# Expert feed-forward of a two-block network: first products in FP32 on 32-row groups of TensorE, in place of one 128-row product of split operands

## Chip, core and metric

The kernel runs on one core of one Trainium2 chip. The time is device microseconds (us) of one launch. TensorE (PE in the profile; PEld is its weight load), VectorE (DVE), ScalarE (ACT) and GpSimd (POOL) run their own instruction streams; SyncE (SP) issues most transfers. They wait for each other by semaphores.

## What is computed

The program computes two convolution-like blocks, each with a feed-forward block of experts. Only the last stage matters here, the second feed-forward. 6,272 tokens (32 images of 14x14) of 256 channels are cut into 8 heads of 32 channels; every head of every token goes through all 16 experts, of which 2 are kept:

```
t = h.reshape(bs * L_ * H, HD)                 # HD = 32
logits = t @ expert_emb
w = jax.nn.softmax(logits, axis=-1)
topw, topi = jax.lax.top_k(w, K)               # K = 2 of E = 16
hmid = jax.nn.gelu(jnp.einsum('td,edi->tei', t, W1) + b1, approximate=False)   # 32 -> 128
eo = jnp.einsum('tei,eio->teo', hmid, W2) + b2                                 # 128 -> 32
...
out = comb.reshape(bs, L_, d)
return out @ Wo + bo
```

The "first product" is the one with `W1`: it contracts over 32 values only. The second contracts over 128.

## The kernel before

Everything ahead of this stage is untouched by the change. The stage has a short setup block and a main block.

**Units and slots.** The tokens are worked off in 49 units `w` (256 tokens x 4 heads, 1,024 columns of head vectors; the last one is 128 tokens x 8 heads). Each unit meets 16 experts, in 4 groups `g` of 4 experts; 49 x 4 = 196 groups. The main block runs over slots `k`: in slot `k` TensorE makes the first products of the four experts of group `k` and the second products of group `k - 1`. An expert of a unit has the running number `m = 4k + e`, from 0 to 783.

**TensorE's order in a slot** is written out by hand: `first(4k)`, then what `EXTRAS` has for the slot (`fold`: sum of the four experts' partial results; `last`: the product with `Wo`; `route`: transposes of router weights, L2040), `first(4k+1)`, `first(4k+2)`, then `second(k-1, 0)` and `second(k-1, 1)`, then `first(4k+3)`. So four `first` stand in a row between one pair of `second` and the next.

**Buffers.** `first(m)` writes 128 x 1,024 values to `psA[m % 3]` (two PSUM banks, one for each half `b` of the columns), and waits for `Q["gel"] >= m - 2`: ScalarE must have finished expert `m - 3`. ScalarE applies Gelu to each `psA` (L2238) and writes `hid`, eight deep. `second(g, b)` (L2192) puts its four experts side by side in the four column groups of the array, 128x32 each, into one of two `psY` buffers, and waits until all four Gelus of group `g` are done. VectorE weighs the result with the router's gates (L2259, `weigh`), into `gacc` for the first group of a unit and into `gsum` for the other three; GpSimd adds `gsum` to `gacc` (L2171).

**The first product before.** Operands are FP32R ("reduced", one pass on TensorE). The 32 contracted rows stand four times in the 128 partitions: `w1_r` holds rounded weights in rows 0 to 31 and 64 to 95 and what rounding left in the other two quarters; `x_r` holds rounded tokens in rows 0 to 63 and the rest of them in rows 64 to 127. One 128-row product adds the four partial products. `stk` (profile name `xv`) holds the FP32 tokens, read from `hs_d` four times by `heads_load`; GpSimd's `split` makes `x_r` of it, once for each unit (L2155 rounds, L2157 subtracts). VectorE makes `w1_r` once in the setup block (L2109, L2113).

**Router.** Gates are made in 16 parts (T = 16 chunks of 392 tokens), by 16 VectorE steps for each part (`route`, L2004 to L2027), two in a slot, behind that slot's `weigh` on VectorE. The last two steps (i = 14 and 15, L2025 and L2027) of a part stand three slots before its gates are needed; one slot later TensorE transposes the result (L2040), VectorE copies it (L2048) and SyncE stores it (L2054). Fifteen parts are made in the main block, one in the setup block.

Of the kernel before, what the change touches and what calls it, by code (L numbers as in the profile page):

```python
# [81 lines left out]
def build(nc, x, c1T, c2T, c3T, invts, lut1, lut2, lut3, bn1, bn2, bn3, routerT, w_moe,  # L82
          se_w1T, se_b1, se_w2T, se_b2, se_wgT, se_bg, wm, bm, emb, w1, b1, w2, b2, wo, bo, out):
    with ExitStack() as ctx:
# [1817 lines left out]
        NG = 4 * NU  # L1902
        NB = 2
        PARTS = [(c * UT, min(UT, NTOK - c * UT)) for c in range(-(-NTOK // UT))]
        w1_s = BIG[:, 0:NE * HID].rearrange("p (e i) -> p e i", e=NE)
        hid = BIG[:, 0:16 * BLK].rearrange("p (m c) -> p m c", m=8)
        gacc = BIG[:, 16 * BLK:20 * BLK].rearrange("p (a c) -> p a c", a=2)
        gsum = BIG[:, 20 * BLK:24 * BLK].rearrange("p (a c) -> p a c", a=2)
# [1 line left out]
        fin = BIG[:, 30 * BLK:30 * BLK + 2 * UT].rearrange("p (a c) -> p a c", a=2)  # L1910
        stk = xv[:].rearrange("p a u h c -> p (a u h c)")[:, 0:4 * BLK].rearrange("p (a c) -> p a c", a=2)
        comb = ex[:].rearrange("p h c -> p (h c)")[:, 0:2 * UT].rearrange("p (a c) -> p a c", a=2)
        w1_r = sb("w1_r", [128, NE, HID], F32R)
        w2_s = sb("w2_s", [HID, NE, HD])
        b1_s = sb("b1_s", [HID, NE])
        b2_s = sb("b2_s", [128, 4])
        wo_s = sb("wo_s", [128, 2, C])
        bo_s = sb("bo_s", [128, 2])
        foldm = sb("fold", [128, HD])
        x_r = sb("x_r", [128, 2, NB * BLK], F32R)  # L1920
        Q = {k: sem(f"q_{k}") for k in ("w", "set", "hi", "lo", "mm1", "gel", "put", "got", "acc", "rt")}
        q_wst = sem("q_wst")
        q_ex = [sem(f"q_ex{a}") for a in range(2)]
        q_stk = [sem(f"q_stk{a}") for a in range(2)]
# [130 lines left out]

        def heads_load(eng, w):

            wait(eng, Q["lo"], w - 1)
            tok, n, head, heads = UNITS[w]
            for r in range(4):  # L2060
                eng.dma_start(stk[32 * r:32 * r + 32, w % 2, 0:heads * n].rearrange("p (q c) -> p q c", q=heads),
                              hs_d.ap()[32 * head:32 * (head + heads), tok:tok + n].rearrange(
                                  "(q p) c -> p q c", q=heads)).then_inc(q_stk[w % 2], 16)
# [10 lines left out]
        with nc.Block() as block:  # L2074
            @block.sync
            def _(eng):
                route_load(eng, 0)
                for q in range(4):
                    eng.dma_start(w1_s[32 * q:32 * q + 32], w1).then_inc(Q["w"], 16)
                eng.dma_start(w2_s[:], w2).then_inc(Q["w"], 16)  # L2080
                eng.dma_start(b1_s[:], b1).then_inc(Q["w"], 16)
                eng.dma_start(b2_s[:], b2).then_inc(Q["w"], 16)
                eng.dma_start(wo_s[:], wo.rearrange("(h p) e -> p h e", p=128)).then_inc(Q["w"], 16)
                eng.dma_start(bo_s[:], bo).then_inc(Q["w"], 16)
                eng.wait_ge(Q["w"], 9 * 16)
                route_store(eng, 0, 0)
                eng.wait_ge(q_wst, stored_gates(1))

            @block.tensor
            def _(eng):  # L2090
                route_pe(eng, 0, 0)

            @block.gpsimd
            def _(eng):
                eng.iota(rev_i[:], pattern=[[-1, NE]], base=NE, channel_multiplier=0).then_inc(Q["set"], 1)
                eng.wait_ge(Q["set"], 1)
                eng.tensor_copy(rev16[:], rev_i[:]).then_inc(Q["set"], 1)
                eng.wait_ge(Q["set"], 2)
                eng.memset(foldm[:], 0.0).then_inc(Q["set"], 1)
                for r in range(4):  # L2100
                    eng.wait_ge(Q["set"], r + 3)

                    eng.affine_select(out=foldm[:], in_=foldm[:], compare_op=ALU.not_equal, fill=1.0,
                                      base=-32 * r, pattern=[[-1, HD]], channel_multiplier=1).then_inc(Q["set"], 1)

            @block.vector
            def _(eng):
                eng.wait_ge(Q["w"], 9 * 16)
                eng.tensor_copy(w1_r[:], w1_s[:]).then_inc(Q["hi"], 1)  # L2109
                eng.wait_ge(Q["hi"], 1)  # L2110
                for row in (32, 96):
                    rows = slice(row, row + 32)
                    eng.tensor_tensor(w1_r[rows], w1_s[rows], w1_r[rows].bitcast(F32), ALU.subtract)  # L2113
                eng.wait_ge(Q["set"], 2)
                route(eng, 0, range(RT2))
                route_copy(eng, 0, 0)

            @block.scalar
            def _(eng):
                eng.preload_act_table_set("gelu_and_others")  # L2120

        with nc.Block() as block:
# [24 lines left out]

            @block.gpsimd
            def _(eng):
                def split(w):  # L2150

                    wait(eng, q_stk[w % 2], (w // 2 + 1) * 64)

                    wait(eng, Q["mm1"], 16 * (w - 1))
                    eng.tensor_copy(x_r[:, w % 2], stk[:, w % 2]).then_inc(Q["hi"], 1)  # L2155
                    wait(eng, Q["hi"], w + 2)
                    eng.tensor_tensor(x_r[64:128, w % 2], stk[64:128, w % 2], x_r[64:128, w % 2].bitcast(F32),  # L2157
                                      ALU.subtract).then_inc(Q["lo"], 1)

                    wait(eng, Q["lo"], w + 1)  # L2160

                split(0)
                for w in range(NU):
                    if w + 1 < NU:
                        split(w + 1)
                    for g in range(1, 4):
                        a = 3 * w + g - 1

                        wait(eng, Q["got"], done_group(4 * w + g))
                        wait(eng, Q["acc"], a)  # L2170
                        eng.tensor_tensor(gacc[:, w % 2], gacc[:, w % 2], gsum[:, a % 2], ALU.add).then_inc(Q["acc"], 1)  # L2171

            @block.tensor
            def _(eng):
                def first(m):
                    w = m // 16
                    if m % 16 == 0:
                        wait(eng, Q["lo"], w + 1)

                    wait(eng, Q["gel"], m - 2)  # L2180
                    for b in range(NB):
                        mm = eng.matmul(psA[m % 3][:, b * BLK:(b + 1) * BLK], w1_r[:, m % 16],  # L2182
                                        x_r[:, w % 2, b * BLK:(b + 1) * BLK], start=True, stop=True)
                    mm.then_inc(Q["mm1"], 1)

                def second(g, b):
                    use = BLOCK_USE[g, b]
                    wait(eng, Q["gel"], 4 * g + 4)

                    wait(eng, Q["got"], use - 1)  # L2190
                    for e in range(4):
                        mm = eng.matmul(psY[use % 2][32 * e:32 * e + 32, :], w2_s[:, g % 4 * 4 + e],  # L2192
                                        hid[:, (4 * g + e) % 8, b * BLK:(b + 1) * BLK], start=True, stop=True,
                                        tile_position=(0, 32 * e))
                    mm.then_inc(Q["put"], 1)

                def fold(w, use):
                    tok, n, head, heads = UNITS[w]

                    wait(eng, Q["acc"], 3 * w + 3)  # L2200
                    wait(eng, Q["got"], use - 1)
                    for q in range(heads):
                        mm = eng.matmul(psY[use % 2][q % 4 * 32:q % 4 * 32 + 32, q // 4 * n:(q // 4 + 1) * n], foldm[:],  # L2203
                                        gacc[:, w % 2, q * n:(q + 1) * n], start=True, stop=True,
                                        tile_position=(0, q % 4 * 32))
                    mm.then_inc(Q["put"], 1)

                def last(c, m_, use):
                    n = PARTS[c][1]

                    wait(eng, Q["got"], max(use - 1, EXTRA_USE["fold", 4 * min(2 * c + 1, NU - 1) + 6] + 1))
                    for h in range(2):
                        mm = eng.matmul(psY[use % 2][:, 0:n], wo_s[:, h, m_ * 128:(m_ + 1) * 128], comb[:, h, 0:n],  # L2213
                                        start=(h == 0), stop=(h == 1))
                    mm.then_inc(Q["put"], 1)

                for k in range(SLOTS):
                    for e in range(4):
                        if k < NG:
                            first(4 * k + e)  # L2220
                        if e == 0 and "fold" in EXTRAS[k]:
                            fold(FOLD[k], EXTRA_USE["fold", k])
                        if e == 0 and "last" in EXTRAS[k]:
                            last(*LAST[k], EXTRA_USE["last", k])
                        if e == 0 and "route" in EXTRAS[k]:
                            route_pe(eng, ROUTE[k], EXTRA_USE["route", k])
                        if e == 2 and 0 < k <= NG:
                            for b in range(NB):
                                second(k - 1, b)
# [110 lines left out]
```

## Time and profile before

| | us |
|---|---|
| median of 3 runs | 2679.44 (2677.61 to 2683.54) |
| the profiled execution | 2666.76 |
| its span, first to last instruction | 2665.0 |
| first Gelu of the last stage starts | 1659.56 |
| last Gelu starts | 2652.53 |

The profile is of one execution, which was 0.5% under the median; differences are worked out on it. "Busy" of TensorE adds the time in which at least one matmul is under way, and matmuls overlap; "PEclk" is the granted clock as a share of 2.4 GHz. In timelines, instructions of one line that follow each other are merged: start, time until the last of them ends, and their count. An FP32 matmul leaves two records, an FP32R matmul one.

### The profile page before, as it was taken

What the parts mean: (1) busy time and instruction counts of PE and PEld (TensorE: products, weight loads), DVE (VectorE), ACT (ScalarE), POOL (GpSimd) and SP (SyncE); (2) the same over time, 40 slices, a digit from 0 to 9 for tenths busy, and PEclk for the clock granted to TensorE, in tenths of its full rate; (3) what the DMA queues carried; (4) which work ended last, traced back from release to release, by engine and by line L of the source; (5) the groups of instructions that cost most, each with busy time, mean ns of one, the idle gap of its engine ahead of it and who ended that gap; (6) DMA issues with size and microseconds to landing.
All of it is one profiled execution on the core that took longest, in us unless ns stands there. A gap on an engine that the chain in (4) does not pass through costs nothing. (4 is left out here: it accounts for less than half of the span.)

```text
span 2665.0 us, 36717 instructions
## 1 busy us (share of the span) xinstructions
PE 2113.5 (79%) x12844; PEld 1169.9 (44%) x12845; DVE 1414.4 (53%) x2158; ACT 1291.9 (48%) x1634; POOL 982.1 (37%) x725
## 2 busy tenths in 40 slices
PE   2899549999696873777488882899998989899998
PEld 0444235555354652665255551344443434344344
DVE  3566324554456762222255643585857666675843
ACT  0444302222253330111134431888887878888787
POOL 4332121110102664000644201555555545555554
PEclk7899858999797665999588985999999989999999
DMA  1100112220514432555222113555554646555554
GB/s 29 31 26 20 37 47 59 60 60 26 201 65 133 129 108 73 173 173 161 70 72 76 61 46 85 132 140 142 149 143 129 162 111 163 134 146 151 134 138 113
DMA packets 217335, 273.69 MB, mean 103 GB/s; under 512 B 50374, under 2 KB 173846, under 8 KB 217046
## 3 DMA queue, kind: packets, MB, share of 16 engines
q1 hardware_dynamic: 186934, 228.54, 31.5%
q0 software_dynamic: 12288, 25.72, 3.2%
q10 hardware_dynamic: 17952, 17.31, 1.8%
q8 instruction: 98, 1.61, 0.3%
q14 instruction: 63, 0.52, 0.1%
HBM read 202.58 MB, written 68.83 MB: 102 GB/s over the span
## 5 line engine op out<-in xcount | busy, mean ns | idle before, releaser
L2238 ACT ACTIVATE BIG<-psA,b_s 128x1024 f32<-128x1024 f32 x784 | 811.5, 1115 | 227.5 <-PE psA L2182 227.5
L2182 PE MATMUL psA<-x_r,w_r 128*128 128x512 f32 x1568 | 482.7, 430 | 45.8 <-ACT BIG L2238 28.2
L2171 POOL TENSOR_TENSOR BIG<-BIG 128x1024 f32<-128x1024 f32 x147 | 367.2, 2498 | 387.3 <-DVE BIG L2259 187.1
L2259 DVE SCALAR_TENSOR_TENSOR BIG<-psY,b_s,BIG 128x512 f32<-128x512 f32 x392 | 289.0, 747 | 301.7 <-PE psY L2192 282.3
L2182 PEld LDWEIGHTS psA<-x_r,w_r 128*128 128x128 f32 x1568 | 273.9, 192 | 312.1 <-ACT BIG L2238 225.7
L2192 PE MATMUL psY<-BIG,w_s 128*32 128x512 f32 x3136 | 398.7, 622 | 11.7 <-DVE BIG L2275 7.3
L2192 PEld LDWEIGHTS psY<-BIG,w_s 128*32 128x32 f32 x3136 | 82.0, 111 | 218.2 <-issue 130.4
L1143 POOL DMA_INDIRECT xg_d<-xnb,SLOT x128 | 136.8, 1069 | 105.4 <-issue 80.9
L666 DVE TENSOR_REDUCE b_nm<-psN 112x32 f32<-112x512 f32 x128 | 83.1, 686 | 159.9 <-PE psN L574 159.4
L1577 POOL DMA_INDIRECT gath<-yg_d,SLOT x128 | 125.5, 980 | 112.6 <-DVE yn L1586 75.7
L1476 PE MATMUL ps<-BIG,xv 128*128 x528 | 132.2, 394 | 39.2 <-ACT xv L1487 29.3
L523 POOL CAST b_pat_r<-BIG 72x3584 fp32r<-72x3584 f32 x16 | 50.8, 3174 | 239.2 <-PE psN L574 203.2
L666 DVE TENSOR_REDUCE a_nm<-psN 98x32 f32<-98x512 f32 x128 | 82.4, 686 | 93.5 <-PE psN L565 93.3
L1487 ACT ACTIVATE xv<-ps 128x512 f32<-128x512 f32 x66 | 39.4, 597 | 188.8 <-PE ps L1465 188.8
L1476 PEld LDWEIGHTS ps<-BIG,xv 128*128 128x128 f32 x528 | 95.7, 191 | 65.0 <-issue 54.4
L2157 POOL TENSOR_TENSOR x_r<-xv,x_r 64x1024 fp32r<-64x1024 f32 x49 | 118.4, 2416 | 3.9
L542 PE MATMUL ps<-BIG,b_wb 72*128 72x392 f32 x256 | 101.1, 541 | 4.0 <-DVE xv L672 4.0
L2155 POOL CAST x_r<-xv 128x1024 fp32r<-128x1024 f32 x49 | 58.4, 1192 | 109.0 <-DMA xv<-hs_d 109.0
L701 ACT ACTIVATE b_exs<-ps 128x1568 f32<-128x1568 f32 x32 | 47.3, 1477 | 104.7 <-PE ps L547 104.7
L574 PE MATMUL psN<-b_wb_r,b_pat_r 73*112 73x128 f32 x512 | 70.5, 284 | 26.7 <-POOL b_pat_r L523 25.9
L574 PEld LDWEIGHTS psN<-b_wb_r,b_pat_r 73*112 73x112 f32 x512 | 60.9, 193 | 47.3 <-POOL b_pat_r L523 26.2
L1571 POOL MEMSET embd<- 128x64 f32 x1 | 0.2, 157 | 211.8 <-POOLq L1448 211.8
(370 smaller groups left out, 3375.3 us busy)
## 6 DMA issues: line engine op xcount, KB each, us to landing
BIG<-wt_d SPq DMA_DIRECT2D x784, 128.0 KB, 2.8
xv<-hs_d SPq DMA_DIRECT2D x196, 128.0 KB, 3.1
xg_d<-ex SPq DMA_DIRECT2D x64, 264.0 KB, 3.8
xv<-xg_d SPq DMA_DIRECT2D x66, 256.0 KB, 2.9
BIG<-ypad_d SPq DMA_DIRECT2D x288, 56.0 KB
xv<-x SPq DMA_DIRECT2D x64, 196.0 KB, 2.6
yg_d<-ex ACTq DMA_DIRECT2D x33, 256.0 KB, 3.2
yg_d<-sq ACTq DMA_DIRECT2D x33, 256.0 KB, 3.2
```

Of the source, the lines that this page charges most:

```text
L542: eng.matmul(ps4[:, i, 0:CH], w_, src, start=True, stop=False)
L574: mm = eng.matmul(psN[0:SR, bank, g * 128:(g + 1) * 128], pat_r[0:KR, bank * 4 + g, sub * SR:(sub + 1) * SR], wb_r[:, bank * 4 + g], start ...
L666: eng.tensor_reduce(dst, src, AX.X, ALU.max, negate=True).then_inc(S["max"], 1)
L1143: eng.indirect_dma_start(xg_d.ap(), bass.IndirectOffsetOnAxis(ap=SLOT[:, t * NSUB + s, j:j + 1], axis=0), xnb[:, t % XB, s], None).then_in ...
L1476: m = eng.matmul(psZ[:, u, r * C:(r + 1) * C], xt[:, u, r, h * 128:(h + 1) * 128], w_moe_s[:, bass.ds(e * (2 * C) + h * C, C)], start=(h = ...
L1577: eng.indirect_dma_start(gath[:, c % GB, 2 * s + j], None, yg_d.ap(), bass.IndirectOffsetOnAxis(ap=SLOT[:, c * NSUB + s, j:j + 1], axis=0) ...
L2157: eng.tensor_tensor(x_r[64:128, w % 2], stk[64:128, w % 2], x_r[64:128, w % 2].bitcast(F32), ALU.subtract).then_inc(Q["lo"], 1)
L2171: eng.tensor_tensor(gacc[:, w % 2], gacc[:, w % 2], gsum[:, a % 2], ALU.add).then_inc(Q["acc"], 1)
L2182: mm = eng.matmul(psA[m % 3][:, b * BLK:(b + 1) * BLK], w1_r[:, m % 16], x_r[:, w % 2, b * BLK:(b + 1) * BLK], start=True, stop=True)
L2192: mm = eng.matmul(psY[use % 2][32 * e:32 * e + 32, :], w2_s[:, g % 4 * 4 + e], hid[:, (4 * g + e) % 8, b * BLK:(b + 1) * BLK], start=True, ...
L2238: eng.activation(hid[:, m % 8], psA[m % 3][:], ACT.Gelu, bias=b1_s[:, m % 16:m % 16 + 1]).then_inc(Q["gel"], 1)
L2259: eng.scalar_tensor_tensor(out=dst, in0=psY[use % 2][:], scalar=b2_s[:, g % 4:g % 4 + 1], in1=wb[:, g % 3, b * BLK:(b + 1) * BLK], op0=ALU ...
```

## The change

The first product reads FP32 weights and tokens directly. Each product uses 32 rows of the array only: expert `m` with column half `b` takes row group `2 * (m % 2) + b`, so the two halves of one expert stand in two row groups and the next expert in the other two. `w1_s` gets a buffer of its own. `w1_r`, `x_r`, VectorE's preparation of the weights, GpSimd's `split` and the semaphores `hi` and `lo` are gone; TensorE waits for the transfer of the tokens (`q_stk`), and the transfer of unit `w`'s tokens waits for the first products of unit `w - 2` (in the code, of count `16 * (w - 1)`).

```diff
-        w1_s = BIG[:, 0:NE * HID].rearrange("p (e i) -> p e i", e=NE)
...
-        w1_r = sb("w1_r", [128, NE, HID], F32R)
+        w1_s = sb("w1_s", [128, NE, HID])
...
-        x_r = sb("x_r", [128, 2, NB * BLK], F32R)
...
         def heads_load(eng, w):
 
-            wait(eng, Q["lo"], w - 1)
+            wait(eng, Q["mm1"], 16 * (w - 1))
...
                 eng.wait_ge(Q["w"], 9 * 16)
-                eng.tensor_copy(w1_r[:], w1_s[:]).then_inc(Q["hi"], 1)
-                eng.wait_ge(Q["hi"], 1)
-                for row in (32, 96):
-                    rows = slice(row, row + 32)
-                    eng.tensor_tensor(w1_r[rows], w1_s[rows], w1_r[rows].bitcast(F32), ALU.subtract)
...
-                def split(w):
-
-                    wait(eng, q_stk[w % 2], (w // 2 + 1) * 64)
-
-                    wait(eng, Q["mm1"], 16 * (w - 1))
-                    eng.tensor_copy(x_r[:, w % 2], stk[:, w % 2]).then_inc(Q["hi"], 1)
-                    wait(eng, Q["hi"], w + 2)
-                    eng.tensor_tensor(x_r[64:128, w % 2], stk[64:128, w % 2], x_r[64:128, w % 2].bitcast(F32),
-                                      ALU.subtract).then_inc(Q["lo"], 1)
...
                 def first(m):
                     w = m // 16
                     if m % 16 == 0:
-                        wait(eng, Q["lo"], w + 1)
+                        wait(eng, q_stk[w % 2], (w // 2 + 1) * 64)
 
                     wait(eng, Q["gel"], m - 2)
                     for b in range(NB):
-                        mm = eng.matmul(psA[m % 3][:, b * BLK:(b + 1) * BLK], w1_r[:, m % 16],
-                                        x_r[:, w % 2, b * BLK:(b + 1) * BLK], start=True, stop=True)
+                        p = 32 * (2 * (m % 2) + b)
+                        mm = eng.matmul(psA[m % 3][:, b * BLK:(b + 1) * BLK], w1_s[p:p + 32, m % 16],
+                                        stk[p:p + 32, w % 2, b * BLK:(b + 1) * BLK], start=True, stop=True)
                     mm.then_inc(Q["mm1"], 1)
```

TensorE's program before, two slots in the middle of the stage (`psA` rows are first products, `psY` rows second products, a fold or a `last`; the names are buffers):

```order
L2192 MATMUL psY0<-BIG,w2_s 32x512 x4
L2192 MATMUL psY1<-BIG,w2_s 32x512 x4
L2182 MATMUL psA0<-x_r,w1_r 128x512 x2
L2182 MATMUL psA1<-x_r,w1_r 128x512 x2
L2182 MATMUL psA2<-x_r,w1_r 128x512 x2
L2182 MATMUL psA0<-x_r,w1_r 128x512 x2
L2192 MATMUL psY0<-BIG,w2_s 32x512 x4
```

And now, the same place:

```order
L2171 MATMUL psY0<-BIG,w2_s 32x512 x4
L2171 MATMUL psY1<-BIG,w2_s 32x512 x4
L2161 MATMUL psA0<-xv,w1_s 128x512 x2
L2161 MATMUL psA1<-xv,w1_s 128x512 x2
L2161 MATMUL psA2<-xv,w1_s 128x512 x2
L2161 MATMUL psA0<-xv,w1_s 128x512 x2
L2171 MATMUL psY0<-BIG,w2_s 32x512 x4
```

Nothing has moved on TensorE: the same instructions in the same order, with other operands (the line numbers are 21 lower).

GpSimd's program before, in the main block:

```order
L2155 CAST x_r<-xv 128x1024
L2157 TENSOR_TENSOR x_r<-xv,x_r 64x1024
L2171 TENSOR_TENSOR BIG<-BIG 128x1024 x3
L2155 CAST x_r<-xv 128x1024
L2157 TENSOR_TENSOR x_r<-xv,x_r 64x1024
L2171 TENSOR_TENSOR BIG<-BIG 128x1024 x3
```

And now, with the end of the setup block ahead of it:

```order
L2097 MEMSET fold 128x32
L2101 AFFINE_SELECT fold<-fold 128x32 x4
L2072 UNCONDITIONAL_BRANCH
L2141 UNCONDITIONAL_BRANCH
L2149 TENSOR_TENSOR BIG<-BIG 128x1024 x147
```

The two instructions a unit that made `x_r` are gone; the 147 additions stay.

## Rows read from the trace of the kernel before

**Rows 1.** Last stage: length; busy PE, PEld, DVE, ACT, POOL; clock; DMA; GB/s

```profile
1659.00:2655.00 996.00, 909.64 (x5336) 405.31 (x5338) 638.66 (x742) 811.55 (x784) 537.51 (x242) 0.97 0.54 141
```

**Rows 2.** Costliest groups, last stage: count, busy us, mean ns, idle before and releasers

```profile
L2238 ACT ACTIVATE BIG<-psA,b_s 128x1024 f32<-128x1024 f32 x784 | 811.5, 1115 | 227.5 <-PE psA L2182 227.5
L2182 PE MATMUL psA<-x_r,w_r 128*128 128x512 f32 x1568 | 482.7, 430 | 45.8 <-ACT BIG L2238 28.2 <-POOL x_r L2157 17.6
```

**Rows 3.** Timeline of one plain slot: start us, us, engine and line, idle and releaser

```profile
2103.71 4.13 ACT L2238 ACTIVATE BIG<-psA,b_s 128x1024 f32<-128x1024 f32 x4 [0.33 <-PE psA L2182]
...
2104.88 0.73 PE L2182 MATMUL psA<-x_r,w_r 128*128 128x512 f32 x2 [0.29 <-ACT BIG L2238]
2105.54 1.92 PE L2192 MATMUL psY<-BIG,w_s 128*32 128x512 f32 x16
...
2107.39 1.19 PE L2182 MATMUL psA<-x_r,w_r 128*128 128x512 f32 x4
2108.16 1.12 ACT L2238 ACTIVATE BIG<-psA,b_s 128x1024 f32<-128x1024 f32 x1 [0.32 <-PE psA L2182]
```

**Rows 4.** The Gelu's line: count, ns min/median/max, first and last start

```profile
L2238 ACT ACTIVATE BIG<-psA,b_s x784: 1104/1115/1153, 1659.6 to 2652.5; 128x1024 f32<-128x1024 f32 x196
```

**Rows 5.** PE's timeline: four FP32 products on four 32-row groups, 392 and 196 columns

```profile
203.53 0.94 PE L588 MATMUL ps<-a_rzb,b_sel 32*128 32x392 f32 x8
...
755.88 0.61 PE L962 MATMUL ps<-c_rzb,b_sel 32*128 32x196 f32 x8
```

**Rows 6.** Timeline around one transpose of router weights

```profile
2174.34 1.92 PE L2192 MATMUL psY<-BIG,w_s 128*32 128x512 f32 x16
...
2175.94 1.40 DVE L2259 SCALAR_TENSOR_TENSOR BIG<-psY,b_s,BIG 128x512 f32<-128x512 f32 x2
...
2176.99 2.36 POOL L2157 TENSOR_TENSOR x_r<-xv,x_r 64x1024 fp32r<-64x1024 f32 x1
2177.26 2.64 DVE L2025 TENSOR_TENSOR rt<-rt 98x512 f32<-98x512 f32 x1
2177.33 0.64 PE L2203 MATMUL psY<-BIG,fold 128*32 128x256 f32 x8
...
2179.93 0.69 DVE L2027 TENSOR_TENSOR rt<-rt,rs 98x512 f32<-98x512 f32 x1
...
2180.68 0.92 PE L2040 MATMUL psY<-ident,rt 98*128 98x98 f32 x4 [2.71 <-DVE rt L2027]
...
2183.28 3.64 PE L2192 MATMUL psY<-BIG,w_s 128*32 128x512 f32 x16
```

**Rows 7.** Windows of PE right behind that transpose (busy, clock, DMA)

```profile
2181.00:2188.00 7.00, 7.00 (x29) 0.57 0.06 11
```

**Rows 8.** DVE and PE around another transpose of router weights

```profile
2011.22 0.68 DVE L2025 TENSOR_TENSOR rt<-rt 98x512 f32<-98x512 f32 x1
...
2014.71 0.56 PE L2040 MATMUL psY<-ident,rt 98*128 98x98 f32 x4 [2.77 <-DVE rt L2027]
```

**Rows 9.** Timeline of a slot with router steps and a `last`

```profile
1994.45 1.07 PE L2192 MATMUL psY<-BIG,w_s 128*32 128x512 f32 x8 [0.42 <-DVE ex L2268]
...
1996.46 2.39 POOL L2171 TENSOR_TENSOR BIG<-BIG 128x1024 f32<-128x1024 f32 x1 [3.04 <-issue]
...
1996.96 2.44 DVE L2008 TENSOR_TENSOR rt<-rt,rs 98x512 f32<-98x512 f32 x1
...
1999.94 1.07 PE L2192 MATMUL psY<-BIG,w_s 128*32 128x512 f32 x8 [0.51 <-DVE BIG L2275]
```

**Rows 10.** Setup and start of the stage: DVE's preparation, POOL's first `split`

```profile
1622.68 1.23 DVE L2109 CAST w_r<-BIG 128x2048 fp32r<-128x2048 f32 x1 [13.87 <-DMA bo_s<-bo]
1623.95 4.58 DVE L2113 TENSOR_TENSOR w_r<-BIG,w_r 32x2048 fp32r<-32x2048 f32 x2
...
1654.78 1.04 POOL L2155 CAST x_r<-xv 128x1024 fp32r<-128x1024 f32 x1 [39.46 <-DMA xv<-hs_d]
1655.91 2.34 POOL L2157 TENSOR_TENSOR x_r<-xv,x_r 64x1024 fp32r<-64x1024 f32 x1
```

More of the change, by code:

```diff
@@ L1919, in build @@
         foldm = sb("fold", [128, HD])
-        x_r = sb("x_r", [128, 2, NB * BLK], F32R)
-        Q = {k: sem(f"q_{k}") for k in ("w", "set", "hi", "lo", "mm1", "gel", "put", "got", "acc", "rt")}
+        Q = {k: sem(f"q_{k}") for k in ("w", "set", "mm1", "gel", "put", "got", "acc", "rt")}
         q_wst = sem("q_wst")
@@ L2149, in _ @@
             def _(eng):
-                def split(w):
-                    wait(eng, q_stk[w % 2], (w // 2 + 1) * 64)
-                    wait(eng, Q["mm1"], 16 * (w - 1))
-                    eng.tensor_copy(x_r[:, w % 2], stk[:, w % 2]).then_inc(Q["hi"], 1)
-                    wait(eng, Q["hi"], w + 2)
-                    eng.tensor_tensor(x_r[64:128, w % 2], stk[64:128, w % 2], x_r[64:128, w % 2].bitcast(F32),
-                                      ALU.subtract).then_inc(Q["lo"], 1)
-                    wait(eng, Q["lo"], w + 1)
-                split(0)
                 for w in range(NU):
-                    if w + 1 < NU:
-                        split(w + 1)
                     for g in range(1, 4):
@@ L2177, in first @@
                     if m % 16 == 0:
-                        wait(eng, Q["lo"], w + 1)
+                        wait(eng, q_stk[w % 2], (w // 2 + 1) * 64)
                     wait(eng, Q["gel"], m - 2)
                     for b in range(NB):
-                        mm = eng.matmul(psA[m % 3][:, b * BLK:(b + 1) * BLK], w1_r[:, m % 16],
-                                        x_r[:, w % 2, b * BLK:(b + 1) * BLK], start=True, stop=True)
+                        p = 32 * (2 * (m % 2) + b)
+                        mm = eng.matmul(psA[m % 3][:, b * BLK:(b + 1) * BLK], w1_s[p:p + 32, m % 16],
+                                        stk[p:p + 32, w % 2, b * BLK:(b + 1) * BLK], start=True, stop=True)
                     mm.then_inc(Q["mm1"], 1)
```

## Prediction

> **What bounds the kernel now.** I read the busy times by engine first, then the groups of instructions, then the timeline of single slots. Over the last stage's 996 us TensorE is busy for 910, ScalarE for 812 at a granted clock of 0.97 [rows 1]. That alone doesn't say who sets the pace. The groups do: ScalarE's Gelu stands idle for 227.5 us and what ends the idle time is always the first product; the first product in turn waits for the Gelu [rows 2]. TensorE and ScalarE wait for each other in a loop, and the timeline shows the loop [rows 3]. Four Gelus run from 2103.71. When the first of them ends (1.12 us) its `psA` is free, and the third `first` of the slot starts at 2104.88. It takes 0.73. Both `second` start at 2105.54 and take 1.92. The next `first` starts at 2107.39, and the Gelu that waits for it at 2108.16. Added up: 1.17 until the freed buffer is used, 0.73 for a `first` that runs alone, 1.92 for two `second`, 0.77 from the next `first` to its Gelu, less two overlaps of 0.07 where an instruction is started before the last one ends: 4.45 us for a slot. All of it is latency on the loop; four Gelus alone would need 4.13.
>
> From ScalarE's timeline I took the start of every fourth Gelu, so of each slot's first: between the first and the last start in [rows 4] lie 196 slots with 195 such distances, 989 us in all, and the last slot's other three Gelus. They fall into three kinds. **Plain:** 153 slots, 696.1 us: 100 at 4.45, 21 with a fold at 4.68, 32 with a `last` at 4.77. **Mixed:** 27 slots of 5.1 to 6.1, 147.3 us together, where VectorE's router steps are late. **Long:** 15 slots, those of the router's transposes, 145.9 us, 9.73 on average.
>
> **The price of the new first product.** FP32 on four 32-row groups is in the trace of before [rows 5]: four products of 392 columns take 0.94 us, four of 196 columns 0.61. Each product has two records, so the eight records of four products take about two records' time: the four groups run side by side. The slope is 0.33 / 196 = 1.68 ns a column; at 512 columns four products take 0.94 + 120 x 0.00168 = 1.14 us. Two products (one expert) on two groups take the same 1.14, against 0.73 now, where the FP32R pair needs one pass. So one `first` alone grows by 0.41. Could it cost less? Not below the 0.94 of 392 columns; not above 1.9, four records of some 0.4 behind each other plus start.
>
> **A plain slot.** Two places of the loop change. The `first` that waits for the freed buffer runs alone: 0.73 becomes 1.14. Behind `second`, two experts are ready, on four different groups, and take 1.14 together; the Gelu waits for the earlier one, which ends with it: 0.77 becomes 1.14 + 0.04 = 1.18. The slot is 4.45 + 0.41 + 0.41 = 5.27. The other two `first` of a slot are covered: the third in the row takes 0.86 more (two records at 0.43), and its Gelu is due only 2.0 after the slot's first. A fold or a `last` stands where TensorE would now wait for the buffer: it runs in that gap, and its 0.23 or 0.32 goes. I take 5.27 for all 153: 806.3, so **+110 us**.
>
> **Mixed slots.** Here VectorE is the late one. GpSimd's addition holds off VectorE's instructions with two SBUF inputs: L2008 takes 2.44 beside an addition that ends at 1998.85, and the second half of `second` starts only at 1999.94, 0.51 late [rows 9]. The pair of `second` ended at 1995.52 in the slot ahead and at 2001.01 in this one, 5.49 apart. The same VectorE chain stays, the additions too (they are not part of what is removed), and a TensorE loop of 5.27 fits inside 5.49. So **0 us**, between -5 and +10.
>
> **Long slots.** Three things stand in a line [rows 6]. `second` ends at 2176.26, `weigh` at 2177.34 (1.08 later). Then L2025 takes 2.64, beside GpSimd's L2157, which `split` issues just then; L2027 takes 0.69; TensorE, done with its fold at 2177.97, waits 2.71 for them. After that wait the granted clock is 0.57 in the window, so for part of it 1.2 GHz [rows 7], and `second` takes 3.64 instead of 1.92. The next `second` ends at 2186.92, 10.66 after the last. With `split` gone, GpSimd has nothing to do in this slot: the weigh before it is of a unit's first group, which has no addition. In one slot where L2025 met no subtraction it took 0.68, and the four transposes 0.56 [rows 8]. So now: weigh 1.08, L2025 0.68, L2027 0.69, gaps 0.10, transposes 0.56, which makes 3.11; two `first` on four groups 1.14 - 0.07; both `second` 1.92 - 0.07; together 6.03. TensorE is free at about 1.7 (1.07 for its `first`, 0.64 for the fold), so it waits 0.8 instead of 2.71, too little, I think, for the clock to fall. I take 6.0 for 14 of them and 9 for the first, whose 16 steps are pressed into five slots (it is 12.4 now): 93 against 145.9, **-53 us**. If the clock still falls, 1.7 each comes back, 25 us.
>
> **Setup and start.** VectorE's preparation of the weights runs from 1622.68 to 1628.53, straight ahead of the router chain of part 0, and `split(0)` from 1654.78 to 1658.25, straight ahead of the first product [rows 10]. Both go: 5.9 + 3.5, less 0.4 for a slower first product: **-9 us**.
>
> **Transfers.** SyncE now frees the token buffer on the first products of the unit before. That event comes about when SyncE gets to it anyway, and the tokens are used four slots, 20 us, later. 0 us; if it slipped by a slot, gates for two slots on are issued behind it and still land in time.
>
> **Sum:** 110 + 0 - 53 - 9 = +48 us on a span of 2665.0. The profiled execution (2666.76) is 13 us under the median; I add the difference to the median: **2727 us**. Its own range: 2700 (a pair at 1.04 instead of 1.14: 153 x 0.2 less) to 2755 (the clock still falls in long slots).
>
> **Rivals.**
>
> *One expert behind the other* (chance 0.10). Between two experts stands a wait for a semaphore; if that keeps them from running side by side, the third `first` of the row ends at 1.71, not 0.86, after the Gelu starts, and the one that waits for the buffer ends 1.71 + 0.86 = 2.57 after it, against 1.17 + 1.14 = 2.31. That is 0.26 on each plain slot (40 us) and 0.86 on each long one (13): 2780. For it: [rows 5] have no wait inside. Against: the wait is long over when two experts stand ready behind `second`.
>
> *Records in strict order* (0.04). If a group's second record had to start before the next group's first, a pair would take three records, 1.57, twice on the loop: a plain slot of 6.13, 2727 + 168 x 0.86 = 2870. Against: by this, the four products in [rows 5] would take five records of 392 x 0.84 ns, 1.65 us before any start-up; they take 0.94 with it. The Trainium skill states it, in "TensorE: Matmul & The Clock Gate", Part 3 (Packing small matmuls): matmuls start and end in program order, without reordering. Whether the order of the program is that of the records, no row here shows.
>
> *Faster* (0.04). A 32-row FP32 record may stream a column each cycle of 2.4 GHz when weights are fresh in the array: 0.21 for 512 columns instead of 0.43. A pair alone is then 0.71, a slot 4.45 - 0.02 - 0.02 = 4.41, and only the gains of the long slots and of the start are left: 2727 - 168 x 0.86 = 2582. It decides from a plain slot of 5.27 - 48 / 153 = 4.96 down. Against: [rows 5] give 0.84 ns a column and record, two cycles. The Trainium skill's formula for the gap of matmuls (same page, Back-to-back issue gap), N / 2.4 + 2.5 ns, gives 216 ns for 512 columns and that very result; it is for one pass, and the row disagrees with it for FP32.
>
> *The clock* (0.03). If 32 busy rows didn't keep the clock up, every TensorE term of a plain slot doubles: 1.17 + 2.28 + 3.7 + 2.3 = 9.4, over 3300 us. Against: TensorE's gaps in a plain slot get shorter, not longer.
>
> *No change* (0.03): terms of the long and mixed slots larger than I have them.
>
> **Numbers.** The forecast holds 0.76. A measurement here tells about 0.2% (5 us) from no change. Slower: 0.76 + 0.10 + 0.04 + 0.03 = 0.93; within: 0.03; faster: 0.04. For 8 in 10 I take the forecast's range and let it reach to the first rival: 2700 to 2775.
>
> **What would show it.** Plain slots: distances of 5.27 between each slot's first Gelu, the pair alone at 1.14 in the timeline, idle time of ScalarE from 227 to some 350 us. Fold and `last` slots no longer than plain ones. Long slots near 6, L2025 at 0.68, no fall of the clock behind them. Mixed ones as they are. Wrong it would be made by a pair that is not 1.14, by two experts that don't run side by side, or by long slots that stay long.

## The result, and the profile after

| | before | changed |
|---|---|---|
| median, 10 runs each, interleaved | 2683.11 us (2662.8 to 2696.61) | 2723.22 us (2709.78 to 2746.15) |
| ratio, 95% interval | 1 | 1.0163 (1.0124 to 1.0203) |
| profiled execution: time / span | 2666.76 / 2665.0 | 2715.0 / 2712.4 |
| first to last Gelu of the stage | 1659.56 to 2652.53 | 1657.12 to 2700.80 |

The changed kernel is slower by 1.6%. The forecast was 2727 against 2679, 1.8%. Runs of one kernel spread over 1.3% here, so below I compare single slots of the traces (the plain ones of one trace agree to some 0.03 us) and use the medians for the sum.

The last stage of the changed kernel: the window of all engines (columns as in [rows 1]), then the costliest groups, which answer to [rows 2].

```profile
1659.00:2702.00 1043.00, 996.20 (x6884) 305.07 (x6881) 598.50 (x741) 814.84 (x783) 359.29 (x146) 0.99 0.50 134
```

```profile
L2217 ACT ACTIVATE BIG<-psA,b_s 128x1024 f32<-128x1024 f32 x784 | 816.7, 1114 | 264.0 <-PE psA L2161 263.5
L2161 PE MATMUL psA<-xv,w_s 32*128 32x512 f32 x3136 | 567.8, 639 | 48.8 <-ACT BIG L2217 34.9 <-DMA xv<-hs_d 13.9
L2171 PE MATMUL psY<-BIG,w_s 128*32 128x512 f32 x3136 | 381.3, 601 | 0.2 <-ACT BIG L2217 0.2
```

TensorE is now busy for 996 of 1043 us, and the group of first products is still what the Gelu waits for. The records of the first product have doubled. A plain slot, on the timeline, against [rows 3]:

```profile
2128.76 4.13 ACT L2217 ACTIVATE BIG<-psA,b_s 128x1024 f32<-128x1024 f32 x4 [1.12 <-PE psA L2161]
...
2129.93 1.13 PE L2161 MATMUL psA<-xv,w_s 32*128 32x512 f32 x4 [0.35 <-ACT BIG L2217]
2130.99 1.92 PE L2171 MATMUL psY<-BIG,w_s 128*32 128x512 f32 x16
...
2132.84 1.99 PE L2161 MATMUL psA<-xv,w_s 32*128 32x512 f32 x12
...
2134.02 2.12 ACT L2217 ACTIVATE BIG<-psA,b_s 128x1024 f32<-128x1024 f32 x2 [1.12 <-PE psA L2161]
```

The reader can add the loop up as before: the Gelu starts at 2128.76, its buffer is used from 2129.93 (1.17), the lone `first` takes 1.13 where it took 0.73, the two `second` 1.92 as before, and from the next `first` to its Gelu pass 1.18 where it was 0.77. The slot is 5.26. ScalarE now stands idle 1.12 us in it, against 0.33.

The two columns of the next table are the distances between the starts of each slot's first Gelu, summed over the same slots of both traces.

| slots | before, us | changed, us | forecast |
|---|---|---|---|
| 153 plain (with fold or `last` too) | 696.1 | 805.9 | +110 |
| 27 mixed | 147.3 | 144.0 | 0 |
| 15 long | 145.9 | 89.5 | -53 |
| setup block's first transfer to first Gelu | 46.29 | 37.25 | -9 |

That is +109.8, -3.3, -56.4 and -9.0, together +41. The span grew by 47.4; the other 6.6 us, less 0.4 in what the table leaves out behind the start of the last slot, stand ahead of the stage: its setup block starts at 1619.87 instead of 1613.27, in code that the change doesn't touch (last section).

A long slot of the changed kernel, against [rows 6]:

```profile
2032.82 0.68 DVE L2023 TENSOR_TENSOR rt<-rt 98x512 f32<-98x512 f32 x1
2033.08 0.64 PE L2182 MATMUL psY<-BIG,fold 128*32 128x256 f32 x8
...
2033.54 0.69 DVE L2025 TENSOR_TENSOR rt<-rt,rs 98x512 f32<-98x512 f32 x1
...
2034.28 0.56 PE L2038 MATMUL psY<-ident,rt 98*128 98x98 f32 x4 [0.56 <-DVE rt L2025]
...
2034.77 1.14 PE L2161 MATMUL psA<-xv,w_s 32*128 32x512 f32 x8
...
2035.84 1.92 PE L2171 MATMUL psY<-BIG,w_s 128*32 128x512 f32 x16
```

Lines are 2 lower here: L2023 is the step that was L2025. It takes 0.68 where it took 2.64, TensorE waits 0.56 us instead of 2.71, and `second` keeps its 1.92. The two `first` behind the transposes, two experts, take 1.14 together. All fourteen such slots take 5.68; the first one, whose 16 steps are pressed into five slots, takes 10.01.

### The profile page after: what moved, and what is told of

Read it like the earlier page. It is cut to its first block and busy times, and to the rows that moved or that the text cites. A ratio compares the mean times of both kernels' runs of the same rounds, so it can differ in the third digit from the quotient of the medians.

```text
span 2712.4 us, 39703 instructions
## 1 busy us (share of the span) xinstructions
PE 2189.8 (81%) x14412; PEld 1060.8 (39%) x14413; DVE 1367.8 (50%) x2155; ACT 1296.3 (48%) x1634; POOL 798.5 (29%) x627
## 5 line engine op out<-in xcount | busy, mean ns | idle before, releaser
L2161 PE MATMUL psA<-xv,w_s 32*128 32x512 f32 x3136 | 567.8, 639 | 48.8 <-ACT BIG L2217 34.9
L2171 PE MATMUL psY<-BIG,w_s 128*32 128x512 f32 x3136 | 381.3, 601 | 0.2 <-ACT BIG L2217 0.2
L2161 PEld LDWEIGHTS psA<-xv,w_s 32*128 32x128 f32 x3136 | 180.3, 185 | 389.0 <-issue 197.2
L1502 DVE COPY ex<-ps 128x512 f32<-128x512 f32 x33 | 22.8, 692 | 94.2 <-PE ps L1476 94.2
L1845 PE MATMUL ps<-xv,wm_s 128*128 128x392 f32 x128 | 52.6, 560 | 19.5 <-DVE xv L1642 15.4
L1502 DVE COPY sq<-ps 128x512 f32<-128x512 f32 x33 | 22.8, 692 | 86.3 <-PE ps L1476 86.3
```

The source lines that it names most:

```text
L2161: mm = eng.matmul(psA[m % 3][:, b * BLK:(b + 1) * BLK], w1_s[p:p + 32, m % 16], stk[p:p + 32, w % 2, b * BLK:(b + 1) * BLK], start=True, s ...
```

## Experiments

Each was run beside the kernel before. "Stage" is the sum of the 195 distances: 989.2 us before, 1039.4 changed.

**1. Can two experts not run side by side?** The changed kernel, all experts on row groups 0 and 1:

```diff
-                        p = 32 * (2 * (m % 2) + b)
+                        p = 32 * b
```

> The changed kernel with every expert on row groups 0 and 1, so that two experts can't run side by side; everything else as changed. Theory (TensorE's loop): behind `second` the three ready `first` now stand in one row of 1.07, 1.93 and 2.79 us, and the one that waits for its buffer ends at 3.65 after `second` instead of 3.42 (1.11 to the Gelu, 1.17, 1.14). A plain slot goes from 5.25 to 5.48, a long one by 0.9: some +48 us on the changed kernel, 2771. Rival (the wait for a semaphore between two experts keeps them apart in the changed kernel already): no change, 2723, and the same 5.25.

Measured: 2874.06 us, ratio 1.074 (1.065 to 1.083), stage 1184.9. Plain slots 5.49, as forecast. But slots with a fold take 6.26 and those with a `last` 6.75, where the expectation had forgotten them. TensorE's timeline of the row behind `second`, in a slot with fold and transposes:

```profile
2087.49 1.99 PE L2161 MATMUL psA<-xv,w_s 32*128 32x512 f32 x8
2089.40 0.64 PE L2182 MATMUL psY<-BIG,fold 128*32 128x256 f32 x8
2089.97 0.56 PE L2038 MATMUL psY<-ident,rt 98*128 98x98 f32 x4
2090.46 1.99 PE L2161 MATMUL psA<-xv,w_s 32*128 32x512 f32 x8
2092.38 1.92 PE L2171 MATMUL psY<-BIG,w_s 128*32 128x512 f32 x16
```

Two experts (x8) take 1.99 here and 1.14 in the changed kernel (the row at 2034.77 above). So in the changed kernel two experts do run side by side, across the wait between them, and the rival is out. Its price was mis-sized: 53 us in the prediction (2780 against 2727), 145 on the stage when measured, because ahead of a fold both experts, and behind it both again, are on the path.

**2. Both halves on one group.**

```diff
-                        p = 32 * (2 * (m % 2) + b)
+                        p = 32 * (2 * (m % 2))
```

> The changed kernel with both column halves of an expert on one row group (group 0 for even experts, 2 for odd), so the halves run one behind the other. Theory: one `first` alone is four records, 1.14 + 0.86 = 2.0 us, and it stands twice on the loop: a plain slot 5.25 + 1.72 = 6.97, the whole some 3055 us. Rival (the two halves share something else, such as the read of the tokens, and the price of a `first` is not in its records): less than half of that, under 2890.

Measured (one execution): 3146.16 us, span 3144.4. The usual slot is 6.95 (forecast 6.97), so the price of a `first` is that of its records: 1.13 when the halves stand side by side, 0.86 more when not. 33 of the 195 are longer, most of them 8.6 to 10.3; all 195 together are 93 us over 6.95 each, which is about what the run was over its forecast of 3055. Windows of TensorE over such a stretch and the one behind it (length, busy, clock, DMA share, GB/s):

```profile
2277.00:2297.00 20.00, 20.00 (x71) 0.66 0.42 103
2298.00:2320.00 22.00, 22.00 (x111) 1.00 0.43 117
```

TensorE was busy for all of the 20 us and the granted clock was 0.66 all the same, so for two thirds of it 1.2 GHz.

**3. GpSimd's `split` kept in the changed kernel**, for work that nobody reads. The main part of the edit; left out are `x_r`, its semaphores, and the wait of the tokens' transfer for `Q["lo"]`:

```diff
+                def split(w):
+                    wait(eng, q_stk[w % 2], (w // 2 + 1) * 64)
+                    wait(eng, Q["mm1"], 16 * (w - 1))
+                    eng.tensor_copy(x_r[:, w % 2], stk[:, w % 2]).then_inc(Q["hi"], 1)
+                    wait(eng, Q["hi"], w + 1)
+                    eng.tensor_tensor(x_r[64:128, w % 2], stk[64:128, w % 2], x_r[64:128, w % 2].bitcast(F32),
+                                      ALU.subtract).then_inc(Q["lo"], 1)
+                    wait(eng, Q["lo"], w + 1)
+
+                split(0)
                 for w in range(NU):
+                    if w + 1 < NU:
+                        split(w + 1)
```

> The changed kernel with GpSimd's `split` kept as work whose result nobody reads, at its old place in GpSimd's program; the tokens' buffer also waits for it. Theory as predicted (the removed `split` is what shortened the long slots): VectorE's L2025 (one line number changed) is held for 2.64 us again, TensorE waits 2 us more, the clock falls behind it: long slots 9 to 9.5 instead of 5.68, 2723 + 54 = 2777 us. Rival (a longer slot gives the transfer of the tokens time, so that the subtraction is over, or nearly, when L2025 starts): long slots at most 6.3, at most 2733 us.

Measured: 2758.62 us, ratio 1.0318 (1.0214 to 1.0421), stage 1074.5: +35 on the changed kernel, between the two forecasts. Plain slots stay at 5.25. Of the 14 long ones behind the first, seven take 7.06 to 7.33 and seven 8.6 to 9.2, and the timeline and the windows tell why (two long slots; L2024 and L2026 are the last two router steps, L2152 the subtraction):

```profile
1964.16 2.36 POOL L2152 TENSOR_TENSOR x_r<-xv,x_r 64x1024 fp32r<-64x1024 f32 x1
...
1964.99 2.07 DVE L2024 TENSOR_TENSOR rt<-rt 98x512 f32<-98x512 f32 x1
...
1967.85 0.56 PE L2039 MATMUL psY<-ident,rt 98*128 98x98 f32 x4 [1.95 <-DVE rt L2026]
...
1969.40 1.92 PE L2188 MATMUL psY<-BIG,w_s 128*32 128x512 f32 x16
```

```profile
1966.00:1973.00 7.00, 5.16 (x40) 1.00 0.29 81
2187.00:2194.00 7.00, 6.68 (x40) 0.76 0.15 43
```

The step stands beside the subtraction, ends 0.54 after it (1967.06 against 1966.52), and takes 1.39 more than its 0.68. TensorE waits 1.95 instead of 0.56, again 1.39, and the slot is 7.07 = 5.68 + 1.39. In the second window the same wait is followed by a clock of 0.76, and the slot is 8.7. So both parts of my account hold, each with its number; and the rival has a share, since with longer slots the subtraction comes 0.6 us earlier against the step (a hold of 2.07 and not 2.64) and a wait of 1.95 was followed by a lower clock in five of eleven slots only. The size that I forecast, all of the long slots back at 9 to 9.5, was wrong: they take 7.97 on average.

**4. The kernel before, router steps one slot earlier.**

```diff
-            begin = max(0, NEEDED[r] - 10)
+            begin = max(0, NEEDED[r] - 11)
```

> The kernel before with the router's 16 steps one slot earlier (they begin 11 slots ahead of need, not 10). Theory (TensorE waits in the long slots for a chain that is merely late): no wait at the transposes, no fall of the clock, long slots about 5.2 instead of 9.7, the first about 9 instead of 12.4: -65 us, 2618 us. Rival (VectorE has no room one slot earlier, since the last steps then stand beside a weigh that GpSimd's addition holds off, so the lateness moves into `second`): half of it at most, over 2650 us, with mixed slots 2 us longer.

Measured: 2627.14 us, ratio 0.9804 (0.9728 to 0.988). This kernel beats both. Stage 941.3. Timeline at its transposes:

```profile
2007.76 0.64 PE L2203 MATMUL psY<-BIG,fold 128*32 128x256 f32 x8
2008.33 0.56 PE L2040 MATMUL psY<-ident,rt 98*128 98x98 f32 x4
...
2008.66 1.17 PE L2182 MATMUL psA<-x_r,w_r 128*128 128x512 f32 x4
...
2009.76 1.92 PE L2192 MATMUL psY<-BIG,w_s 128*32 128x512 f32 x16
```

No wait, no fall of the clock: fourteen long slots of 4.99, where they took 9.5 on average. The first one stays at 12.56 where I forecast 9: its steps begin at slot 0 already, so the edit doesn't move them. Of the 64 us that the fourteen give, some 15 come back: the slot where the last two steps now stand, beside one of GpSimd's additions and a `last`, is 5.82 instead of 4.77, fourteen times. That is the rival's effect; it takes back a quarter of the gain, not half.

**5. The changed kernel with the same edit.**

> The changed kernel with the router's 16 steps one slot earlier. Theory (a slot is TensorE's loop): the 0.56 us that TensorE still waits at the transposes goes, and what is left of a long slot fits in the gap where TensorE waits for a buffer: long slots 5.25 to 5.3 instead of 5.68, some -7 us: 2716. Rival (VectorE's steps then fall beside GpSimd's additions, as in the kernel before with the same edit, where slots four after a unit's start grew from 4.77 to 5.82): those slots grow to 5.8 too, and the sum is 0 to +5.

Measured: 2724.14 us, ratio 1.0198 (1.0145 to 1.025), stage 1038.8, so 0.6 less than without the edit. Both ends came true and cancel: long slots 5.25 (-6), mixed ones -2, and slots with the last steps 5.79 instead of 5.25 (+7.5). The changed kernel had little lateness left to remove.

**6. The kernel before, `split` moved** behind the unit's first addition (and `split(1)` ahead of the loop):

```diff
                         eng.tensor_tensor(gacc[:, w % 2], gacc[:, w % 2], gsum[:, a % 2], ALU.add).then_inc(Q["acc"], 1)
+                        if g == 1 and 0 < w < NU - 1:
+                            split(w + 1)
```

> The kernel before with GpSimd's `split` of the next unit behind the unit's first addition, not ahead of it; the router's steps at their old slots. Theory (what makes long slots long is the subtraction that holds VectorE's L2025, and the fall of the clock behind the wait): L2025 takes 0.68, TensorE waits some 0.8 us, the clock stays, long slots 5.9 instead of 9.7: -50 us, 2633. Rival (the chain of steps is late by itself, and the hold only takes time in which it would wait anyway): long slots above 8, less than -25 us.

Measured: 2688.35 us, ratio 1.0064 (1.0031 to 1.0097), stage 999.9. The forecast of the sum (2633) was wrong, that of the long slots right: all fourteen take 5.82. Its timeline, first at the transposes, then at the start of the next unit:

```profile
2022.43 0.68 DVE L2025 TENSOR_TENSOR rt<-rt 98x512 f32<-98x512 f32 x1
...
2023.89 0.56 PE L2040 MATMUL psY<-ident,rt 98*128 98x98 f32 x4 [0.76 <-DVE rt L2027]
...
2025.33 1.92 PE L2193 MATMUL psY<-BIG,w_s 128*32 128x512 f32 x16
...
2031.60 2.36 POOL L2157 TENSOR_TENSOR x_r<-xv,x_r 64x1024 fp32r<-64x1024 f32 x1
...
2034.01 1.20 PE L2183 MATMUL psA<-x_r,w_r 128*128 128x512 f32 x4 [1.64 <-POOL x_r L2157]
```

Without the subtraction beside it the step takes 0.68, TensorE waits 0.76, the clock stays. But the moved `split` ends too late for the unit that needs it, and TensorE waits for it, 1.64 us here, once in nearly every unit: 47 waits, 66.9 us in all. That is my edit's own price: `split` now stands behind an addition that comes a slot later than I had counted.

**7. The kernel before with both edits.**

> The kernel before with both: `split` behind the unit's first addition and the router's steps one slot earlier. Theory: long slots at 5.0 as with the earlier steps alone; nothing more from the moved `split`, since the last steps no longer stand beside it: within 10 us of the earlier steps alone (2627), so 2617 to 2637. Rival (the two add up): under 2600.

Measured: 2708.95 us, ratio 1.014 (1.0083 to 1.0198), stage 1013.7: outside both ranges. Long slots 5.0, as with the earlier steps alone; the late `split` costs as in experiment 6, and the distance that ends with a unit's first Gelu grows to 5.9 to 6.7. It tells nothing more of the change.

**8. One pass on 32-row groups.** The kernel before with `w1_r[p:p + 32, ...]` and `x_r[p:p + 32, ...]`, `p` as in the change.

> The kernel before, `split` and prepared weights kept, but each first product uses only the 32 rows of one row group (as in the changed kernel) with its FP32R operands. It leaves out three of the four partial products in which the rounded values and their rests are multiplied, so the output is less exact or wrong; it is run for its time. Theory (the loop, with the price of a `first` as its only term that changes): a `first` alone is one record of 0.50 us for both halves side by side instead of 0.73, and behind `second` the Gelu can start 0.54 after it instead of 0.77. The loop would be 3.99, under ScalarE's four Gelus, so ScalarE sets the pace: plain, fold and `last` slots 4.0 to 4.1, mixed and long ones nearly as before: -85 us, 2590 to 2610. Rival (row groups help FP32 alone, since one-pass products follow each other as fast anyway): plain slots stay at 4.4 to 4.45, less than -15 us.

Measured: 2612.3 us, ratio 0.9761 (0.9712 to 0.981), stage 932.6. Plain slots 4.02, from 4.45; the long ones are 10.1 on average without the first, from 9.5. TensorE's timeline of a plain slot:

```profile
2091.89 0.50 PE L2183 MATMUL psA<-x_r,w_r 32*128 32x512 f32 x2 [0.50 <-ACT BIG L2239]
2092.32 1.92 PE L2193 MATMUL psY<-BIG,w_s 128*32 128x512 f32 x16
2094.18 0.51 PE L2183 MATMUL psA<-x_r,w_r 32*128 32x512 f32 x4
2094.91 0.50 PE L2183 MATMUL psA<-x_r,w_r 32*128 32x512 f32 x2 [0.22 <-ACT BIG L2239]
```

The lone `first` takes 0.50 and even the three behind `second` are now held by the Gelu: ScalarE sets the pace, four Gelus a slot. The loop's arithmetic holds for the plain slots on this side too. The sum was forecast too large: 57 us less on the stage, not 85. TensorE's folds and second products now wait 60.8 us for VectorE, where it was 14.4, and the granted clock is 0.93 (1665 to 2600), where it was 0.97 over the stage. What the change pays is the second record of FP32, not the 32 rows.

## Why the prediction was right

The time (2723 against 2727) and its two large terms, +110 and -56, came out by the steps that were forecast. That the sum is so near is in part luck. What the change does in the stage and its setup is +41, not +48: 3 us from the mixed slots, 3 from the long ones. In the pair of traces the 6.6 us from ahead of the stage, which the change doesn't touch, made up for it. The medians are 40 us apart, and half of what lacks to 48 is hidden by the median before: 2683 over ten runs, and not the 2679 over three that the forecast starts from.

- *The price of a `first`.* Forecast 1.14 from the slope of [rows 5], measured 1.13. It stands twice on the loop; forecast slot 5.27, measured 5.25 to 5.26. Experiments 1, 2 and 8 changed only how the first products run and moved plain slots to 5.49, 6.95 and 4.02, where 5.48, 6.97 and 4.0 to 4.1 were expected.
- *Fold and `last` slots no longer than plain ones.* So it is: 5.25 for both.
- *Mixed slots.* Forecast 0 between -5 and +10, measured -3.3, but by the forecast's mechanism only in part. Fourteen take 5.41, VectorE's chain still being the late one: in the slot at 1891.03 its L2254 ends at 1893.11, the second half of `second` starts at 1893.23 behind it, and the pair takes 2.09 instead of 1.92. The other thirteen, 5.1 to 6.1 before, take the 5.25 of a plain slot: there TensorE's loop sets the pace, and VectorE fits inside. I had VectorE's chain keep its length in all.
- *Long slots.* Forecast 6.0, measured 5.68. The mechanism was right: the step at 0.68, the clock stays. From the end of `second` to the end of the transposes it takes 2.76, where I had 3.11: the weigh ends 0.8 behind `second`, not 1.08, and L2023 follows it without a gap. So the wait is 0.56, not 0.8. The first long slot went the other way, 10.01 for 9. Experiment 3 puts `split` back and gets 1.39 of hold and, in part, the clock's fall; experiment 6 takes it away on the kernel before, and the wait falls to 0.76 and the slot from 9.5 to 5.82. Experiment 4 reaches the same from the other side, by making the chain early. The gain is about half wait and half clock: in the kernel before, three of the fourteen showed no fall of the clock and took 7.77; to 5.68 that is 2.1 each, 29 us for fourteen, and the other 25 us are what the clock cost. One reading in the prediction was wrong, without a part in the sum. In the slot of [rows 8] the subtraction did not stay away; it stood beside the next step, which took 2.72, and TensorE waited 2.77 there too:

```profile
2011.35 2.76 POOL L2157 TENSOR_TENSOR x_r<-xv,x_r 64x1024 fp32r<-64x1024 f32 x1
...
2011.93 2.72 DVE L2027 TENSOR_TENSOR rt<-rt,rs 98x512 f32<-98x512 f32 x1
```

- *Setup and start.* Forecast -9, measured -9.0.
- *What was missed.* At the start of the stage TensorE is at 1.2 GHz (clock 0.50) for its first 13 us, 1655.0 to 1667.9; in the kernel before it was so for 3 us, 1658.3 to 1661.3. The second slot takes 8.28, 3 us over the others. I had put 0.4 on it. And I named 350 us for ScalarE's idle time; it is 264, which is what the sum gives: 227 and 50 for the longer slots, less 9 for the earlier start and less 5 in which it is busy. A slip in a sentence, not in the sum.
- *The rivals.* "One expert behind the other" is out, and was priced at less than half of what experiment 1 measured for it. "Records in strict order" is out: the four records of a lone pair take 1.13 us in the plain slot, where that rival wanted 1.57. The rule behind it (the Trainium skill's "TensorE: Matmul & The Clock Gate", Part 3, matmuls start and end in program order) so does not hold for the two records of each FP32 matmul, if the program's order is taken as that of its instructions; no run tests another reading of it. "Faster" needed one record's price; experiment 8 shows what that would have given, 4.02 a slot, and that FP32 doesn't. "The clock" is out for this kernel, at 0.99 over the stage; but with both halves of an expert on one group (experiment 2) the clock did fall, to 0.93 over 1660 to 3135.

The work taken off GpSimd was a real gain; that is the lesson of the long slots. The change gives back 65 us, 56 of them there, and takes 110. Most of the 56 can be had without it: experiment 4 makes the stage 48 us shorter with one number.

## What to carry to other kernels

Before changing what an instruction costs, find how often it stands on the loop that sets the pace and how often it is covered: here two of four, which is why a `first` that grew by 0.4 us cost 0.8 us a slot and not 1.6. Work taken off an idle engine can still pay, where that engine holds another one that somebody waits for; look for VectorE instructions that take several times their usual length beside GpSimd's. And where a wait for a chain is long, try starting the chain earlier before making its parts cheaper, and count for every moved piece the slot in which its result is really there.

## What was not expected of the hardware

- With both halves of an expert on one 32-row group (experiment 2) the granted clock fell to 1.2 GHz for part of stretches in which TensorE was busy throughout (0.66 over 20 us); with the halves on two groups it was 0.99 over the stage (experiment 1, and the changed kernel). Why is open; no run tells the rows of the array from the pattern of the instructions.
- The same wait of TensorE at the transposes was sometimes followed by a fall of the clock and sometimes not. Behind the first long slot: of eleven waits of 1.95 us in experiment 3 five were, of its three of 2.21 to 2.45 two, of the fourteen of 2.7 to 2.8 in the kernel before eleven; of the fourteen of 0.56 (changed kernel) and the fourteen of 0.76 (experiment 6) none.
- The stretch ahead that scatters tokens by 128 indirect transfers took a different time in each execution, though its code is the same. The group's line of the kernel before, of the changed one and of experiment 7 (count, ns min/median/max, first and last start):

```profile
L1143 POOL DMA_INDIRECT xg_d<-xnb,SLOT x128: 955/959/1954, 847.1 to 1047.8; - x128
```

```profile
L1143 POOL DMA_INDIRECT xg_d<-xnb,SLOT x128: 955/959/1958, 843.7 to 1055.7; - x128
```

```profile
L1143 POOL DMA_INDIRECT xg_d<-xnb,SLOT x128: 955/959/1954, 841.5 to 1063.2; - x128
```

  From first to last start they are 200.7, 212.0 and 221.7 us. Here the 6.6 us ahead of the changed kernel's stage arise (11.3 here, less 3.4 by which the stretch began earlier, and what follows). Over all ten traces the stretch takes 200.7 to 225.8 us and the last stage's setup block starts at 1613.3 to 1639.2; the kernel before has the shortest and earliest, experiment 2 the longest and latest. Most of the spread between runs may arise here; the traces show one execution of each kernel, so that is not shown.
